# The order of loads and first projections, and transposed scores in one bank a turn, in a four-layer attention kernel

## What was changed

A turn is now always one group and one chunk, in all units: it takes one of the two banks in alternation and has an exponential of its own (the code for turns of two stays, but no turn has two). The bursts of probs times values stay as they were. In units 0 and 1 the pieces of keys and values are computed in another order. The loads at the start change places: the queries' weights come before those of the first small keys, and the image values' weights before the text values'. The later part of x comes in two loads in place of one. Some durations and arrival times that the scheduler takes for granted change as well, so that the order of steps on all engines is computed anew.

The diff, cut to its core (where `PIECES[layer(u)]` became `pieces(u)` and nothing else changed, it is left out):

```diff
+FIRST_PIECES = [
+    [("K", 0), ("K", 1), ("K", 2), ("V", 1), ("V", 2), ("V", 0)],
+    [("V", 1), ("V", 2), ("K", 0), ("K", 1), ("V", 0), ("K", 2)],
+]
...
+def pieces(u):
+    return FIRST_PIECES[u] if u < len(FIRST_PIECES) else PIECES[layer(u)]
...
 def turns(u):
 
-    bursts = [(g,) for g in range(GROUPS)] if layer(u) == 3 else BURSTS
-    return [(groups, c) for groups in bursts for c in range(NT)]
+    return [[(g, c)] for g in range(GROUPS) for c in range(NT)]
...
 def turn_banks():
 
     banks, clear, last, single = [], [], [0, 0], 0
     for u in range(UNITS):
-        for groups, _ in turns(u):
-            if len(groups) == 2:
+        for turn in turns(u):
+            if len(turn) == 2:
                 used = (0, 1)
             else:
                 used, single = (single,), 1 - single
...
         first, span = 0.14, 0.76
-        steps += [(first + span * (3 * groups[0] + len(groups) * (c + 0.5) - 0.5) / CHUNKS, "b", u, k)
-                  for k, (groups, c) in enumerate(turns(u))]
+        taken = 0
+        for k, turn in enumerate(turns(u)):
+            steps.append((first + span * (taken + 0.5 * len(turn) - 0.5) / CHUNKS, "b", u, k))
+            taken += len(turn)
...
-LANDED = {"kip": 9.4, "k": 11.0, "q": 16.0, "v": 17.0, "vip": 19.0, "context": 20.0, "small_k": 14.5}
+LANDED = {"kip": 7.8, "k": 9.6, "q": 12.8, "small_k": 16.2, "vip": 19.4, "v": 21.4, "context": 23.6}
...
                 if u == 0:
-                    plan.begin[last] = LANDED["vip" if kind == "V" else "k" if part == 2 or i == 2 else "kip"]
+                    plan.begin[last] = LANDED[("vip" if i else "v") if kind == "V" else "k" if part == 2 or i == 2 else "kip"]
...
-            elif u == 2:
-                plan.steps[q][4].append(("SP", "x", 0, 0))
+            elif u == 2 or u == 4:
+                plan.steps[q][4].append(("SP", "x", 0, u // 2 - 1))
...
             for k in range(2):
                 for n in range(4):
-                    add("DVE", "rows", k, n, 2.1, slots[0] + 20.0 + 42.0 * k + 5.0 * n, [("DVE", "segments", 0, 0), ("DVE", "q2", 0, 1)])
-            for kind, us, at, moves in (("left", 2.6, 55.0, 4.0), ("Sv", 1.2, 60.0, 5.4), ("x", 2.6, 65.0, 3.5), ("WO", 1.3, slots[1] + 20.0, 1.5)):
+                    add("DVE", "rows", k, n, 1.2, slots[0] + 20.0 + 42.0 * k + 5.0 * n, [("DVE", "segments", 0, 0), ("DVE", "q2", 0, 1)])
+            for kind, us, at, moves in (("left", 2.6, 55.0, 4.0), ("Sv", 1.2, 60.0, 5.4), ("x", 2.6, 65.0, 1.3)):
                 add("SP", kind, 0, 0, us, at, [packs[-1], packed[1]], "later", moves=moves)
+        if u == 1:
+            for kind, n, us, moves in (("x", 1, 2.6, 2.4), ("WO", 0, 1.3, 1.5)):
+                add("SP", kind, 0, n, us, slots[1] + 20.0, [packs[-1]], "later", moves=moves)
...
-        for k, (groups, c) in enumerate(turns(u)):
-            g = groups[-1]
-            b = pe("b", u, k, 0.21 * len(groups), [("ACT", "M2", u, 0), ring("b", TURN_CLEAR[turn_base(u) + k] - 1),
+        values = [("ACT", "v", u, p) for p, (kind, _) in enumerate(pieces(u)) if kind == "V"][-1]
+        for k, turn in enumerate(turns(u)):
+            g, c = turn[-1]
+            burst = BURSTS[burst_of(g)] if l < 3 else (g,)
+            b = pe("b", u, k, 0.21 * len(turn), [("ACT", "M2", u, 0), ring("b", TURN_CLEAR[turn_base(u) + k] - 1),
                                      past("DVE", "H", u - 1) if k == 0 and not past_scores(u - 1) else None,
                                      ("DVE", "Xt", 0, 0) if u == 0 and k == 0 else None,
                                      ("DVE" if u < 2 else "ACT", "rows", u, 3) if u < 3 and k == 0 else None])
             freed = []
-            for gn in [u * GROUPS + grp - 3 for grp in groups] if c == 0 else []:
+            for gn in [u * GROUPS + grp - 3 for grp, chunk in turn if chunk == 0]:
                 if gn >= L3 * GROUPS:
                     freed.append(("DVE", "z", gn // GROUPS, NT * (gn % GROUPS) + 2))
                 elif gn >= 0:
                     freed.append(("PE", "pv", gn // GROUPS, BURSTS[burst_of(gn % GROUPS)][-1]))
-            e = follow("ACT", "e", u, k, 0.2 + 0.38 * len(groups), [b] + freed)
-            burst = groups
-            if c < NT - 1:
+            e = follow("ACT", "e", u, k, 0.2 + 0.38 * len(turn), [b] + freed)
+            if c < NT - 1 or g != burst[-1]:
...
-        x_first, x_rest = sem("x_first"), sem("x_rest")
+        x_in = [sem(f"x_in{i}") for i in range(3)]
...
             load_w("L0_k", WA["k"], w0_in["k"])
             sp.dma_start(CS[:, :, :, :],
                          ins["ctx_small"].rearrange("(k p) g n -> p k g n", p=128)).then_inc(tokens_in, 16)
+            load_q(0)
             load_w("S0_k", WS["S0_k"], small_in[0])
-            load_q(0)
...
-                    load_x(2, B, x_rest)
+                    load_x(4 if n else 2, B if n else 4, x_in[1 + n])
...
-                    pe.wait_ge(v_ready, NT * u + i + 1)
+                    pe.wait_ge(v_ready, NT * u + [w for w, _ in pieces(u)[:n + 1]].count("V"))
...
-                        for name in {"K": ["kip"], "V": ["v", "vip"]}[kind]:
+                        for name in ["kip"] if kind == "K" else ["vip"] if i else ["vip", "v"]:
...
-                    pe.wait_ge(x_first if b == 0 else x_rest, 64)
+                    pe.wait_ge(x_in[min(b // 2, 2)], 64)
...
-                groups, c = turns(u)[k]
+                turn = turns(u)[k]
...
-                for which, g in zip(TURN_BANKS[n], probs_order(u, groups)):
+                for which, (g, c) in zip(TURN_BANKS[n], by_place(u, turn)):
                     for j in range(4):
                         h = 4 * g + j
...
             load_ctx(0)
-            load_x(0, 2, x_first)
+            load_x(0, 2, x_in[0])
             load_v("S1_k", WS["S1_k"], small_in[0])
+            load_v("L0_vip", WA["vip"], w0_in["vip"])
             load_v("L0_v", WA["v"], w0_in["v"])
-            load_v("L0_vip", WA["vip"], w0_in["vip"])
             load_ctx(1)
...
             def exponentials(u, k):
-                groups, c = turns(u)[k]
+                turn = by_place(u, turns(u)[k])
                 n = turn_base(u) + k
                 act.wait_ge(st_ready, n + 1)
-                for g in groups if c == 0 else ():
+                for g in [g for g, c in turn if c == 0]:
                     before = u * GROUPS + g - 3
                     if before >= L3 * GROUPS:
                         act.wait_ge(z_ready, NT * (before + 1 - L3 * GROUPS))
                     elif before >= 0:
                         act.wait_ge(pv_done, len(BURSTS) * (before // GROUPS) + burst_of(before % GROUPS) + 1)
-                r = rows_of(layer(u), c)
+                r = rows_of(layer(u), turn[0][1])
                 used = TURN_BANKS[n]
-                places = [(u * GROUPS + g) % 3 for g in probs_order(u, groups)]
-                nc.scalar.activation(PT_ALL[0:r, places[0]:places[-1] + 1:max(1, places[-1] - places[0]), c, :],
+
+                p0, p1 = [(u * GROUPS + g) % 3 for g, _ in (turn[0], turn[-1])]
+                c0, c1 = turn[0][1], turn[-1][1]
+                probs = PT_ALL[0:r, p0:p1 + 1:p1 - p0, c0, :] if p1 > p0 else PT_ALL[0:r, p0, c0:c1 + 1, :]
+                nc.scalar.activation(probs,
                                      ST_ALL[0:r, used[0]:used[-1] + 1, 0:4 * SQ],
                                      ACT.Exp, scale=SCALE).then_inc(exp_done, 1)
```

More of the change, by code:

```diff
@@ L108, in piece_base @@
 def piece_base(u):
-    return sum(len(PIECES[layer(v)]) for v in range(u))
+    return sum(len(pieces(v)) for v in range(u))
 def two_segments(u):
@@ L145, in turn_of @@
 def turn_of(u, g, c):
-    return [g in groups and c == chunk for groups, chunk in turns(u)].index(True)
+    return [(g, c) in turn for turn in turns(u)].index(True)
 def turn_banks():
@@ L192, in parts_of @@
 def parts_of(u, p):
-    kind, i = PIECES[layer(u)][p]
+    kind, i = pieces(u)[p]
     if kind == "K" and i == 2:
@@ L206, in kv_us @@
     l = layer(u)
-    kind, i = PIECES[l][p]
+    kind, i = pieces(u)[p]
     t0, t1 = SEGS[l][-1]
@@ L220, in fractions @@
     if s + 1 < UNITS:
-        fill = [(p, part) for p in range(len(PIECES[layer(s + 1)])) for part in range(parts_of(s + 1, p))]
+        fill = [(p, part) for p in range(len(pieces(s + 1))) for part in range(parts_of(s + 1, p))]
         steps += [(k / len(fill), "kv", s + 1, n) for k, n in enumerate(fill)]
@@ L270, in tile_modes @@
     if kind == "kv":
-        what, i = PIECES[layer(u)][n[0]]
+        what, i = pieces(u)[n[0]]
         if what == "K" and i == 2 or what == "V" and i == 0 and two_segments(u):
@@ L408, in unit_front @@
         else:
-            p = len(PIECES[layer(u - 2)]) - 1
+            p = len(pieces(u - 2)) - 1
             context = add("ACT", "L", u, 0, 0.5, slots[u - 2], [("PE", "kv", u - 2, (p, parts_of(u - 2, p) - 1))],
@@ L413, in unit_front @@
         packs = []
-        for p, (kind, i) in enumerate(PIECES[l]):
```

(23 more changed lines are left out.)

## What the kernel has to compute

```python
q, k, v = heads(x @ w_q), heads(ctx @ w_k), heads(ctx @ w_v)
p = softmax(q @ k.T / sqrt(16))             # layers 0 and 2: text (77 tokens) and the rest apart, outputs added
out = merge(p @ v) [+ small groups of 4 to 16 tokens with their own k, v]
# layer 3 also: qsem = l2norm(p @ ctx); its products with 4 normed tokens enter the small group's softmax
x = out @ w_out + b_out + x
```

## Where the time went without the edit

| | us |
|---|---|
| median of 3 runs | 1253.28 (1252.75 to 1254.67) |
| profiled execution, its own time | 1251.85 |
| its span | 1250.0 |
| PE busy in the span | 1215.7 (97%) |
| PE busy in 0 to 100 us | 85.75 |
| PE busy in 100 to 800 us (most of layers 0 to 2) | 694.04 |
| PE busy in 800 to 1250 us (layer 3) | 435.95 |
| ScalarE (ACT) busy in the span | 455.2 (36%) |
| VectorE (DVE) busy in the span | 710.1 (57%) |

### One profiled run, no edit

The page is one execution under the profiler, slowest core; times in us unless marked ns, Lnnn a source line. Parts: engine busy times, 40 slices in busy tenths (PEclk is TensorE's granted clock), DMA queues, the critical chain, the costliest instruction groups (busy, mean ns, idle before and its releaser), DMA issues.

```text
span 1250.0 us, 29447 instructions
## 1 busy us (share of the span) xinstructions
PE 1215.7 (97%) x11784; PEld 857.8 (69%) x11784; DVE 710.1 (57%) x1826; ACT 455.2 (36%) x879; POOL 216.8 (17%) x396
## 2 busy tenths in 40 slices
PE   8889999999999999999999999999999999999998
PEld 6567777777776777777777777766566666655655
DVE  2556656666656666555555555546555655555553
ACT  2254344444444444453444433323232313131232
POOL 2211111111111111010100000022232322222231
PEclk9999999999999999999999999999999999999899
DMA  7974533444443533444344433311130303020000
GB/s 235 200 203 110 133 93 86 111 105 116 124 113 91 143 95 88 104 120 100 76 112 113 100 92 80 79 35 50 41 83 18 84 6 98 15 51 2 14 2 10
DMA packets 153768, 110.33 MB, mean 88 GB/s; under 512 B 96040, under 2 KB 153564, under 8 KB 153632
## 3 DMA queue, kind: packets, MB, share of 16 engines
q1 hardware_dynamic: 122816, 75.76, 25.6%
q10 hardware_dynamic: 30528, 32.38, 9.0%
q0 software_dynamic: 288, 0.31, 0.1%
HBM read 46.34 MB, written 1.35 MB: 38 GB/s over the span
## 4 chain that ended last, share of the span: by engine, by line
PE 89%; DMA 3%; DVE 2%; issue 2%; ACT 2%; ACTq 1%; POOL 1%; SPq 0%; POOLq 0%; DVEq 0%
PE kv L1315 15%; PE kv L1162 12%; PE kv L1145 11%; PE scores L1217 8%; PE o_acc L1300 8%; PE scores_t L1265 8%; PE misc L1177 6%; PE kv L1137 4%; PE kv L1168 3%; PE kv L1156 3%; PE kv L1151 2%; PE misc L1183 2%; PE o_acc L1297 2%; PE scores_t L1357 2%; PE misc L1242 1%
## 5 line engine op out<-in xcount | busy, mean ns | idle before, releaser
L1564 ACT ACTIVATE probs<-scores_t 128x448 f32<-128x448 f32 (+1 forms) x336 | 234.8, 704 | 332.1 <-PE scores_t L1265 319.4
L1822 DVE TENSOR_REDUCE neg_max<-scores 112x2 f32<-112x154 f32 (+2 forms) x480 | 304.7, 662 | 45.7 <-PE scores L1217 45.3
L1315 PE MATMUL kv<-probs,gram 128*128 128x448 f32 (+1 forms) x480 | 202.2, 553 | 0.0
L1265 PEld LDWEIGHTS scores_t<-q_packed,k_packed 100*128 100x128 bf16 (+3 forms) x1920 | 128.6, 110 | 66.3 <-issue 31.2
L1217 PE MATMUL scores<-k_packed,q_packed 96*112 96x375 bf16 x640 | 159.6, 331 | 5.9 <-DVE neg_max L1822 4.4
L1265 PE MATMUL scores_t<-q_packed,k_packed 100*128 100x112 bf16 (+3 forms) x1920 | 150.6, 215 | 8.3 <-ACT probs L1564 4.3
L2086 POOL TENSOR_TENSOR k_parts<-k_rest,k_parts 128x367 bf16<-128x367 f32 (+3 forms) x96 | 71.0, 740 | 378.3 <-ACT k_parts L1464 375.2
L2126 POOL TENSOR_TENSOR gp<-gp 128x448 f32<-128x448 f32 x79 | 89.8, 1137 | 264.8 <-DVE gp L1883 264.8
L1883 DVE TENSOR_TENSOR gp<-kv,probs 128x448 f32<-128x448 f32 (+1 forms) x120 | 74.9, 624 | 102.0 <-PE kv L1315 101.3
L1315 PEld LDWEIGHTS kv<-probs,gram 128*128 128x128 f32 (+1 forms) x480 | 84.4, 186 | 68.9 <-issue 63.6
L1819 DVE COPY small_scores<-scores 112x16 f32<-112x16 f32 (+1 forms) x240 | 40.4, 168 | 151.2 <-PE scores L1217 148.1
(11 more groups left out here) (194 smaller groups left out, 1484.2 us busy)
## 6 DMA issues: line engine op xcount, KB each, us to landing
k_packed<-k_parts SPq DMA_DIRECT2D x192, 187.5 KB, 3.6
ctx<-in_ctx ACTq DMA_DIRECT2D x32, 750.0 KB, 5.0
q_packed<-q_parts SPq DMA_DIRECT2D x180, 56.0 KB, 2.0
k_packed<-k_parts SPq DMA_DIRECT2D x192, 23.5 KB, 2.7
k_packed<-k_parts SPq DMA_DIRECT2D x192, 23.4 KB, 2.5
q_packed<-q_parts SPq DMA_DIRECT2D x186, 14.0 KB, 1.8
small_v_rep<-small_v ACTq DMA_DIRECT2D x16, 128.0 KB
wb_k<-in_S_k SPq DMA_DIRECT2D x3, 640.0 KB, 4.7
```

The lines of the kernel that those rows point to most:

```text
L1265: last = mm(ST[which][0:r, j * SQ:(j + 1) * SQ], KP[u % 3][0:XROWS, h, 128 * c:128 * c + r], QP[u % 3][0:XROWS, h, :], start=True, stop=True)
L1315: m = mm(dst[0:r, 0:4 * SQ], GM[u % 3][j][0:rj, 128 * (i - j):128 * (i - j) + r], PT[gn % 3][0:rj, j, :], start=(j == 0), stop=(j == i))
L1564: nc.scalar.activation(PT_ALL[0:r, places[0]:places[-1] + 1:max(1, places[-1] - places[0]), c, :], ST_ALL[0:r, used[0]:used[-1] + 1, 0:4 * ...
L1822: last = v.tensor_reduce(MX[:, s * H + h:s * H + h + 2], SB_[0:SQ, :, t0:t1], AX.X, ALU.max, negate=True)
```

## Expected

PE was taken to set the time almost everywhere. From 1253.3 us, 4 came off for exponential waits, 2 were added for 144 more steps and 4 came off at the start: about 1247 us, range 1239 to 1255.

## Timing with the edit

The kernel now needs 0.71% more time.

The changed kernel took 1262.76 us (median of 4 runs, 1262.32 to 1264.24), the kernel before 1253.38 us (4 runs, 1252.75 to 1254.67). The ratio is 1.0071, with a 95% interval of 1.0056 to 1.0087: slower by 9.4 us. The prediction was 1247 us with a range of 1239 to 1255, faster with a chance of 0.66. It missed in size and in direction.

What follows compares the result with a forecast made beforehand.

Steps and rivals of the forecast that it cites:

- TensorE sets the time almost everywhere: PE busy 694.04 of 700 us from 100 to 800, 85.75 of the first 100; some 6 and 14 us recoverable.
- The waits of scores_t for the exponentials shrink: Layers 0 to 2: one-bank turns let matmuls run during exponentials; about 4 us gained of 4.3 and 12.8 us waits.
- 144 more steps of TensorE with their semaphores cost 2 us: On PE, layers 0 to 2: 144 more steps with semaphores give 2 us back, mostly small gaps between streams.
- The start gives 4 us: First 100 us: earlier queries fill PE's 2.40 us weight wait, perhaps 2 us more; 4 of 14 open us taken.
- Layer 3 changes only by a new order: Layer 3: it already has turns of one group, so only its order changes; no time was put on it.
- the sum of 1247 us: Whole kernel: 1253.3 - 4 + 2 - 4, about 1247 us.
- the strongest way to the other side: On PE, 99% busy: finer turns and new plan add stream changes and waits, 0.06 us per step; slower chance 0.17.
- 1258 us as the worst case: Whole kernel: 1253.3 + 8.6 - 4, with 4 us of waits won and nothing won at the start.
- The chance of slower, 0.17: Whole kernel: slower with 0.17, against faster by over 0.2% with 0.66 and within 0.2% with 0.17.

## Afterwards

### Why the prediction was wrong

1247 us was forecast, a gain of 6 us; the changed kernel took 1262.76 us, 9.4 more than the kernel before. The main cause of the measured loss is the order of steps that the scheduler made anew. It costs time mainly in two places near the start, each of them idle time of TensorE with a half clock behind it: 8.7 us between 69 and 77 us and 7.2 us between 100 and 124 us, by the traces. With an order made for the old turns, each turn then split where it stood and the mask's step moved, the finer turns and the new loads together took 1248.42 us, a ratio of 0.9947 to the kernel before. So neither costs anything by itself that these runs can measure.

- First, the loss at the box mask, a step of VectorE in unit 0 whose result is needed only much later. With the new order of unit 1's pieces the boxes, the last of eight loads from GpSimd, were asked for at 69.23 us and not at 64.80, while VectorE came to the step that needs them sooner. It stood 8.27 us (before 2.34), TensorE 9.45 us (before 2.47), and the clock was 0.53 of full speed between 70 and 80 us. With this step alone moved to a later place the kernel took 1257.78 us for 1262.76, in ratios 1.0037 for 1.0071. With the old turns and the new start the same move took it from 1256.20 to 1250.36 us.
- Second, the loss of the turns' order. The kernel before with finer turns and nothing else took 1260.09 us (ratio 1.0059). VectorE's final normalisation of unit 0 was put ahead of unit 1's small probabilities, TensorE stood 2.81 us with no other work placed there and then ran at 1.2 GHz from 107.0 to 113.9 us, and waits of 1.8, 0.8 and 2.2 us followed near 300 and 333 us. With as many finer turns but the old order, each turn split where it stood, the kernel took 1252.99 us (ratio 0.9990). With only the place near 107 us repaired by hand it took 1258.26 us (ratio 1.0045), so that one place is not the whole of this loss.
- The sum from the runs: a kernel with the new start, the finer turns split in place and the mask's step moved took 1248.42 us; with the scheduler's own order of the finer turns it took 9.4 more (1257.78; 11 by the ratios), and with the mask's step where the plan had it 5.0 more again (1262.76). The runs come from three sets whose medians of the kernel before differ by up to 2.7 us, so each part is known to 2 or 3 us.

Point by point, each step of the prediction in short and then what came of it:

- *TensorE sets the time almost everywhere, and some 6 us between 100 and 800 us and 14 us in the first 100 us lie open.* Right as a bound on the idle time that can be gained; time at half clock comes on top (6.8 us of the first 100 in the kernel before, none in the kernel of 1248.42 us). And it is no bound on what can be lost. Busy time says nothing of how close each engine's fixed order is to running dry.
- *The waits of scores_t for the exponentials shrink, about 4 us of gain.* The mechanism was right: 12.8 us on the weight loads became 5.6, and 4.3 us on the matmuls became 1.9. As matmul waits this is 2.4 us, not 4. With each turn split in place, and nothing else changed, the kernel as a whole gained between -0.02% and 0.22%, 0 to 3 us.
- *144 more steps of TensorE with their semaphores cost 2 us.* Not borne out as a price of the steps themselves. Between 428 and 820 us of the kernel before, where neither of the two kernels is idle for more than 0.2 us or at half clock, the kernel with finer turns alone falls 1.5 us behind, with some 80 more turns: 0.02 us each, about 3 us for all 144 by this estimate. When the turns were split in place no such drift was seen (0.1 us in the same stretch), so it belongs to where the steps stand among others and not to their number; what exactly makes it was not found.
- *The start gives 4 us.* Right until 69 us, where the kernel after was 4.3 us ahead, as worked out above from the work done. The queries began at 14.85 us for 19.65, the wait for the small keys' weights fell from 2.40 to 0.30 us, and that of 2.3 us for a context piece is gone; in their place came waits of 1.19 and 1.74 us at 33 and 36 us. The lead was then given back at the mask. Freed of that wait and with the old turns, the new start is worth 2 to 3 us (ratio 0.9977).
- *Layer 3 changes only by a new order.* Right: over 300 us from 820 us on the lag stays at 10.4 us to the tenth.
- The step that failed: that the sum of 1247 us may be formed from the waits that go and the steps that come, with everything else in its place. The prediction named the new plan as the strongest way to the other side and then priced it at 0.06 us for each of the 144 steps, as an overhead. Its real price came in two pieces, 8.7 and 7.2 us in the trace of the changed kernel, neither in proportion to the number of steps. 1258 us as the worst case was too low for this reason. The chance of slower, 0.17, was too small for a change that has every engine's order computed anew, and the place could be seen in the trace of the kernel before: VectorE waited 2.34 us for the boxes there, and TensorE 2.5 us for the key remainder behind them. A step that already waits for a load waits longer by all that is gained ahead of it, and by all that the load is asked for later.
- The clock was left out of the sum altogether. Some 5.5 of the 10.5 us by which the profiled span grew are time at 1.2 GHz: 26.8 us of TensorE's busy time for 15.7, each at half speed.

### What to carry to other kernels

A change of granularity in a kernel whose order comes from a scheduler is two changes; to price the first, split or merge the steps in place and keep the order, and only then let the order be made anew. Gains ahead of a blocking step that waits for a load do not pass it: look for steps with a small wait for something far from urgent, and move them to where their result is needed. An engine at 97% busy has little to win and much to lose, and an idle stretch of 2 to 3 us may cost as much again in the clock, as the 2.81 us did here with 6.8 us at half clock behind them.

### What the runs showed of the hardware

- The clock can fall after short waits. In the kernel after waits of 1.19 and 1.74 us end at 33 and 36 us, and TensorE is at 1.2 GHz from 35.0 to 41.8; in the kernel with the turns alone waits of 2.81 and 0.62 us were followed by 6.8 us. It isn't fixed: in the kernel of 1248.42 us waits of 1.97 us at 36 us and of 2.33 us at 100 us have no half clock near them. Near the end of layer 3 all kernels have the same two waits of 1.3 and 1.2 us, and the half clock there lasted 10.2 us in the kernel before and 3.4 in the kernel after. That is 3.4 us of difference for the same steps and waits. The clock goes with much of the spread of 1250.6 to 1257.1 us that 18 runs of the kernel before showed in one set: the three with a mean clock of 0.996 took 1250.6 to 1252.2 us, the five with 0.989 or 0.990 took 1255.1 to 1257.1. The Trainium skill, TensorE: Matmul & The Clock Gate, section "What's actually happening", says that the gate knows only two levels; every stretch in these traces is at 1.00 or at 0.50.
- GpSimd can stand still between small loads that it issues. Of eight in a row, each taking it 0.53 to 0.73 us, the fourth and the eighth were issued only after 4.54 and 4.26 us without work (before 6.42 and 6.88 us), which the profile puts down to issue. So the eighth load was asked for 12.9 us behind the first. What the engine waits for there wasn't tried.
- An exponential of one bank takes 544 ns and one of two banks 917 ns, so the split costs 0.17 us a pair by the durations, some 25 us in all. ScalarE's busy time rose by only 9.4 us (455.2 to 464.6), in part since two short ones in a row overlap (0.98 us for two in the timeline). With each turn split in place none of it showed in the time (1252.99 us, ratio 0.9990).
